# Sums of a group of pair products placed three steps behind its last tile instead of two, with ten product buffers

### What does this kernel compute?

```python
e = jnp.stack([tbl_0[ids[:, 0]], ..., tbl_31[ids[:, 31]]], axis=1)   # 512 x 32 x 64
p, q = e[:, ROW], e[:, COL]                                          # the 496 pairs
kp = jnp.einsum('bpj,ipj->bpi', p, kernel)
z = jnp.sum(kp * q, axis=-1)                                         # 512 x 496
h = jnp.concatenate([z, dense_ctx], axis=1)
h = jnp.maximum(h @ W_top1 + b_top1, 0.0)
h = jnp.maximum(h @ W_top2 + b_top2, 0.0)
y = h @ W_top3
```

### What does the change do?

Both constants are changed and nothing else. The sums of a group are issued one step later in TensorE's program, and the copy of a finished chunk of `z_ps` one step later in ScalarE's. `prod` has ten buffers, so a product waits for the sums or row sums of the product ten before it, and the second one-hot buffer, which lies in the last four of them, now overlaps with products 6 to 9 in place of 4 to 7.

```diff
-PROD_BUFS = 8
+PROD_BUFS = 10
...
-LAG = 2
+LAG = 3
 WIDE_LAG = 2
```

### What did one profiled run look like?

The page is one execution under the profiler, slowest core; times in us unless marked ns, Lnnn a source line. Parts: engine busy times, 40 slices in busy tenths (PEclk is TensorE's granted clock), DMA queues, the critical chain, the costliest instruction groups (busy, mean ns, idle before and its releaser), DMA issues.

```text
span 233.6 us, 4123 instructions
## 1 busy us (share of the span) xinstructions
PE 215.7 (92%) x1272; PEld 90.4 (39%) x1272; DVE 166.1 (71%) x175; ACT 132.4 (57%) x935; POOL 103.5 (44%) x110
## 2 busy tenths in 40 slices
PE   0588989799999999999999999899999999999995
PEld 0144433233434443334333344344334443333473
DVE  1699545587689778798689778798698788950043
ACT  2022222202899687945766379999979889921010
POOL 1788777777777777777777770000000000000000
PEclk9999999999999999999999999999999999999999
DMA  5999999111111111111111110000000000000000
GB/s 157 242 325 397 402 387 332 45 28 24 30 31 23 28 30 27 26 31 26 26 28 30 24 30 10 0 1 3 1 0 0 3 1 0 0 3 0 0 0 0
DMA packets 8956, 16.05 MB, mean 69 GB/s; under 512 B 3066, under 2 KB 3706, under 8 KB 8936
## 3 DMA queue, kind: packets, MB, share of 16 engines
q1 hardware_dynamic: 5334, 12.32, 15.9%
q0 software_dynamic: 3328, 3.41, 7.0%
q10 hardware_dynamic: 274, 0.07, 0.1%
HBM read 15.80 MB, written 0.00 MB: 68 GB/s over the span
## 4 chain that ended last, share of the span: by engine, by line
PE 62%; POOL 21%; issue 9%; DMA 3%; DVE 3%; DVEq 0%
PE slot L486 25%; PE z_ps L515 15%; POOL kept L312 14%; PE slot L495 9%; POOL gathered L312 7%; PE slot L531 6%; PE slot L565 3%; DVE prod L410 2%; PE slot L500 2%; DMA ids_sb<-ids 2%; PE f_ps L473 1%; DMA gathered<-tbl,ids_sb 1%; DVE prod L405 1%; PE f_ps L542 0%; DVE slot L431 0%
## 5 line engine op out<-in xcount | busy, mean ns | idle before, releaser
L410 DVE TENSOR_TENSOR prod<-slot,e_pair 128x1024 f32<-128x1024 f32 x92 | 108.2, 1216 | 36.8 <-PE slot L486 32.9
L331 ACT ACTIVATE prod<-prod 128x64 f32<-128x64 f32 x448 | 107.3, 242 | 23.8 <-DVE prod L405 23.5
L486 PE MATMUL slot<-e_pair,k_sb 64*128 64x512 f32 x368 | 93.1, 615 | 0.0
L331 ACT ACTIVATION_READ_ACCUMULATOR prod<-prod 128x1 f32 x448 | 84.1, 188 | 0.0
L312 POOL DMA_INDIRECT gathered<-tbl,ids_sb x72 | 70.8, 984 | 26.1 <-issue 21.6
L486 PEld LDWEIGHTS slot<-e_pair,k_sb 64*128 64x128 f32 x368 | 31.6, 186 | 42.1 <-DVE prod L410 17.8
L515 PE MATMUL z_ps<-prod,select 128*32 128x512 f32 x384 | 46.2, 598 | 1.3 <-DVE prod L410 1.3
L312 POOL DMA_INDIRECT kept<-tbl,ids_sb x32 | 32.0, 1000 | 9.7 <-issue 9.7
L342 ACT COPY e_pair<-f_ps 128x512 f32<-128x512 f32 x16 | 9.3, 580 | 47.7 <-PE f_ps L473 23.9
L405 DVE TENSOR_TENSOR prod<-slot,kept 128x1024 f32<-128x1024 f32 x28 | 34.1, 1216 | 2.0 <-PE slot L495 1.0
L495 PE MATMUL slot<-k_sb,e_pair 64*128 64x256 f32 x224 | 30.2, 388 | 0.6 <-issue 0.6
(11 more groups left out here) (32 smaller groups left out, 66.2 us busy)
## 6 DMA issues: line engine op xcount, KB each, us to landing
early<-tbl SPq DMA_DIRECT2D x6, 240.0 KB
gathered<-tbl,ids_sb POOLq DMA_INDIRECT x72, 2.4
early<-w SPq DMA_DIRECT2D x1, 1024.0 KB
k_sb<-k_pairs SPq DMA_DIRECT2D x1, 960.0 KB, 21.7
k_sb<-k_pairs SPq DMA_DIRECT2D x1, 896.0 KB, 21.1
k_sb<-k_pairs SPq DMA_DIRECT2D x1, 832.0 KB, 19.8
early<-small_ids SPq DMA_DIRECT2D x3, 256.0 KB
k_sb<-k_pairs SPq DMA_DIRECT2D x2, 384.0 KB, 10.0
```

What stands on the lines that cost most here:

```text
L331: last = nc.scalar.activation(rows[:, c, j, p, :], rows[:, c, j, p, :], ACT.Copy, accum_out=z_rows[:, 2 * q + j, at:at + 1])
L410: nc.vector.tensor_tensor(to.rearrange("p (f b) -> p f b", f=2), ps[:].rearrange("p (f b) -> p f b", f=2), other, ALU.mult).then_inc(mults ...
L486: last = nc.tensor.matmul(ps[:, f * B:(f + 1) * B], k_sb[rows, n, :], e_pair[rows, l, :], start=True, stop=True)
```

### How long did it take before?

| what | before |
|---|---|
| median of 3 runs | 235.54 us (235.35 to 236.94) |
| profiled execution, its own time | 235.74 us |
| its span | 233.6 us |
| TensorE (PE) busy | 215.7 us, 92% |
| VectorE (DVE) busy | 166.1 us, 71% |
| ScalarE (ACT) busy | 132.4 us, 57% |
| granted TensorE clock | 1.0 |
| one block or wide product on VectorE | 1216 ns |
| one ACTIVATE of the row sums on ScalarE | 242 ns, x448 |
| last row sum ends; transpose of all row sums starts | 205.19; 207.46 us |

### What did the forecast say?

In the product phase TensorE and VectorE were taken to starve each other in turn; gains of 2.75, 3.3 and 1.2 made 7.2 us, less 1 us for ScalarE: 235.5 - 6.2 = 229.3 us, between 226.8 and 232.6.

### Did it help?

The kernel now needs 1.1% less time.

The changed kernel took 233.0 us (median of 6 runs, 232.63 to 233.97) against 235.5 us before: a ratio of 0.9889, 95% interval 0.9858 to 0.9921. The profiled execution took 232.63 us, its span is 230.6 us.

The account below looks back on a forecast made before the run.

Parts of the forecast that it names:

- Eleven plain groups at 0.25 us each, 2.75 us: Product phase behind stage 9's fields step: sums directly follow the last form instead of awaiting a product, about 0.25 us less each.
- Three groups with a fields step between last tile and sums, 1.1 us each, 3.3 us: Product phase: VectorE keeps two products in place of one, 1.95 - 0.82, about 1.1 us each, 3.3 in all.
- Two groups with the fields step just behind their sums, 0.6 us each: Product phase: the fields step just behind the sums slips into the wait, about 0.6 us each, 1.2 in all.
- 1 us off because ScalarE is nearly full: 1 us deducted from the gain: ScalarE, busy 60.87 of 65 us from 140 to 205, copies fields behind row sums.
- the gain starts behind the fields step of stage 9: Nothing gained until stage 9 lands near 82 us, its fields step ahead of sums 6; 7.2 us gained behind it.
- the tail from the row transpose on keeps its length: End of the kernel: the tail from the row transpose on keeps its order and length.
- 7.2 us: Product phase behind stage 9's fields step: summed gain of eleven plain groups (2.75), three (3.3) and two (1.2) with fields steps.

### Why was the prediction wrong: the sums' wait was already hidden behind the slot wait?

The change made the kernel 2.5 us faster (235.5 to 233.0), where 6.2 us were forecast. The product phase, from the first product behind the fields step of stage 9 to the last product, became 3.14 us shorter. In what follows a product is VectorE's multiplication, a form is TensorE's matmuls for one product, a slot is the PSUM buffer between them, the sums are TensorE's 16 matmuls for a group of eight tiles, and the lag is the number of steps between a group's last tile and its sums. Lag 3 gave an ordinary group 0.07 us, because at lag 2 its sums hardly waited. Most of the gain comes from a few places: from the three groups with a fields step between their last tile and their sums, and from the two extra buffers, which ended a wait of TensorE for ScalarE.

- **Eleven plain groups at 0.25 us each, 2.75 us: this step failed.** A plain group is one without a fields step at its sums. The 0.25 us was the difference between two things that must end before the sums start: the product of the last tile, put at 1.16 plus 0.1 us, and the form ahead of the sums, put at about 1.0 us. Measured from the release of that form, which had waited for a free PSUM slot, they take 1.13 and 1.06 us. In the kernel before, the form released at 118.36 us is followed by the sums at 119.49, 1.13 us later, and a product releases them. In the kernel after, a form released at 88.96 is followed by the sums at 90.02, 1.06 us later, and they wait for no product. So the wait taken away lasted 0.07 us. With lag 3 for seven plain groups only, the product phase fell by 0.48 us against the same kernel with lag 2, 0.07 a group, and the median did not move (234.46 against 234.47 us). The 1.16 us was a third of a row of 3.47 us for three products, but VectorE's products start 1.13 us apart, and such a row holds two of these steps and one whole product of 1.21. The 0.1 us for the release comes ahead of the form as well as ahead of the sums, so it should not have been added.
- **What VectorE's gap behind the sums is made of.** From the start of the sums to the next product that has to wait, 3.03 us pass in both kernels (119.49 to 122.52 before, 90.02 to 93.05 after): 1.85 until the next form starts, the rest for that form and its release. VectorE's two products in the PSUM slots cover 2.20 us of this before and 2.29 after. What is left is its idle time, 0.82 and 0.75 us. Neither the lag nor the buffers of `prod` enter the 3.03 us. The Trainium skill's Perfetto Trace Analysis, under Optimization Strategy, says that one gap repeating on the engine that should be saturated can mean too little SBUF or PSUM for the next tile. Here the repeating gap is on VectorE, while TensorE, the fuller of the two, has no such gap after the change; a later place of the sums with two more SBUF buffers moved VectorE's by 0.07 us. More PSUM slots were not tried.
- **Three groups with a fields step between last tile and sums, 1.1 us each, 3.3 us: right mechanism, mis-sized term.** With lag 3 for these three alone the phase fell by 1.75 us, and the median by 1.15. VectorE's waits behind these sums fell from 1.95, 1.96 and 1.96 to 1.27, 1.39 and 1.07 us, not to 0.82. TensorE has the fields step to do as well: from one group's sums to the next it worked 6.28 us without a gap in the changed kernel, for four products that take VectorE 4.5 us. So VectorE has to stand idle there as long as TensorE's work is this long.
- **Two groups with the fields step just behind their sums, 0.6 us each: failed.** There was no idle time in front of the sums into which it could slip. VectorE's total wait there was 1.41 us before and 1.46 after at stage 12, and 0.98 + 0.33 = 1.31 before and 1.34 after at stage 15.
- **1 us off because ScalarE is nearly full: wrong, and of the other sign.** Without half of its row sums the changed kernel took 232.81 us and its product phase 119.17 in place of 119.18 us. ScalarE had cost time in the kernel before: the copy of the fields of stage 13 stood behind a batch of row sums and TensorE waited 0.61 us for it. With that one copy put ahead of the batch, and nothing else changed, the kernel took 234.57 us against 235.68. The ten buffers end the same wait from the other side, since the product that feeds the batch no longer waits for a buffer: ten buffers with lag 2 took 234.47 us, and two thirds of what they gave the product phase lies there. The prediction had given the buffers no term.
- **That the gain starts behind the fields step of stage 9, and that the tail from the row transpose on keeps its length: right.** The kernels are 0.14 us apart at the first product behind that step. The transpose starts at 207.46 us in a span of 233.6 and at 204.48 in one of 230.6, so the tail is 26.1 us in both.

The parts tried alone add up: 0.97 (buffers) + 0.48 (seven plain groups) + 1.75 (three fields groups) = 3.20 us of the product phase, against 3.14 for the change; counted to the start of the row transpose it is 3.02 against 2.84. Product by product they do not fall in quite the same places: in the changed kernel the lead grows by 0.29, 0.30 and 0.49 us at the three fields groups, by 0.27 us at group 13, with a diagonal product in front of its sums, and by 1.0 us at group 15, just behind ScalarE's late copy; at the fields step ahead of that it falls by 0.2 us. How far the parts overlap there was not separated; lag 3 with eight buffers was not run.

One row could have warned the forecast. From 72 to 203 us TensorE was idle for only 1.88 us before, and the forecast took 7.2 us out of that phase. Rows that count as busy can hold short waits (the form of 118.36 us counts as 1.13 us, though its sums could have followed after 1.06), so TensorE's busy time is no hard floor; but a gain several times its idle time needs such waits to be named, each with its length.

### What carries over to other kernels?

A wait is worth taking away only by what it lasts beyond the next wait on the same engine: here the sums waited for one product, and the form ahead of them had waited for the product before it, so the two waits ended 0.07 us apart. Read a step's length from start to start, and at a place where the same thing releases it: the same form took 0.86 us in a stream of forms and 1.06 us between a slot wait and the sums, and three products in a row of 3.47 us start 1.13 us apart and not 1.16. When a change brings buffers with it, look for waits on buffers on the way to other engines as well, and time the buffers alone.

### What did the runs show of the hardware that had not been expected?

- The four matmuls of a form take 0.86 us back to back, and 1.06 us from the release by a slot wait to sums that nothing else holds (88.96 to 90.02 us). From the 16 matmuls of the sums to the next form it is 1.85 us at either lag, though their row shows 1.92.
- VectorE's products last 1.21 to 1.23 us each but start 1.13 us apart when they follow each other (2.35 us for two, 3.47 for three), so two of them cover 2.27 us.
- Without 448 - 224 = 224 of ScalarE's activations, and 52 us of its busy time, not one product of the changed kernel's phase moved by more than 0.01 us, counted from the first product of the phase.
